# First attention with stationary values in 32-column tiles, third attention with its residual ahead of the sums

## The chip, the core and the metric

The kernel runs on one core of a Trainium2 chip. A core has TensorE (PE; its weight loads are shown apart as PEld), VectorE (DVE), ScalarE (ACT), GpSimd (POOL), SyncE (SP) and DMA queues. Each engine works through its own queue in order and waits on semaphores. The metric is the device time of one execution in microseconds; less is better.

## The reference, cut

Eight layers follow each other on 2 x 1024 tokens of 256 features, all in float32: four attentions, each with a feed-forward layer behind it. The change touches the first attention (16 heads of 16) and the third (16 heads of 64), both over 154 context rows.

```python
x = x + tanh(g_xattn[0]) * L0_xattn(layernorm(x), ctx_1024, ...)
...
x = x + tanh(g_xattn[2]) * L2_xattn(layernorm(x), ctx_1024, mask, ...)

def L0_xattn(x, y, ...):                      # H = 16, D = 16
    q = layernorm_per_head(x @ Wq.T + bq) * D ** -0.5
    k, v = layernorm_per_head(keys of y), values of y
    attn = softmax(einsum('bhnd,bhmd->bhnm', q, k))
    out = einsum('bhnm,bhmd->bhnd', attn, v)  # heads side by side
    return out @ Wproj.T + bproj

def L2_xattn(x, context, mask, ...):          # H = 16, D = 64
    sim = where(mask, einsum('bhid,bhjd->bhij', q, k) * D ** -0.5, -max)
    out = einsum('bhij,bhjd->bhid', softmax(sim), v)
    return out @ Wout.T + b_out
```

## The kernel before

Tokens go through an attention in 16 tiles of 128 (`T`). The 154 context rows are split into 128 and a rest of 26 (`ML`), called left. The order on every engine is written out by hand, one block of code an engine; a wait blocks all that stands behind it in that engine's queue.

**First attention** (`layer0_attention`). A preparation (`layer0_prepare`, a block of its own that ends with a barrier of all engines) makes queries, keys and values. Its last DVE work multiplies the left values by a mask into four block-diagonal matrices (`vl`, L1025) and fills their column of ones (L1027). In the main block a tile takes these steps:

- PE: scores of the next tile into banks 0 to 3 (L708) and left scores into bank 4 (L715). DVE: maxima and differences of the next tile.
- ACT: exponentials in place in `p` (`exps`, L786).
- PE: 20 transposes (`turn`, L730 and L733) through banks 5 and 6; ACT empties them into `pt` (`evacuate`, L794).
- PE: values (`values`, L759). The turned exponentials of a head are the stationary operand, 56 columns of the values move, and the outputs lie in bank 7 as tokens x 17 columns a head; the 17th is the sum of the exponentials. The left heads follow four at a time (L765). Between the two groups stands `turn_out` of the tile before (L740).
- DVE: `normalise` divides by the sums into `osb` (L844, L848). PE: `turn_out` transposes `osb`, ACT copies it to `ot` (`finish`, L800), PE multiplies with the projection's weights (`project`, L746). DVE: `residual` adds to x and takes statistics (L855 to L860).

Normalise works on tile t, turn_out, finish, project and residual on tile t - 1.

**Third attention** (`layer2_attention`). Here the values are stationary already, in 64-column tiles (L2245, left L2250), and DVE normalises the exponentials ahead of the transposes: `normalise` sums (L2353), inverts (L2355) and multiplies (L2357). PE makes queries three tiles ahead in two halves (L2211), scores two ahead (L2224), transposes (L2236), the projection of the tile before (L2258) and the values. Queries, transposes and the projection's result y take turns on banks 4 and 5 in the fixed order `trips`; the second half of the queries reuses the bank of y two tiles before, which DVE's `residual` frees (L2363). On DVE an iteration is maxima of t + 2, normalise of t + 1, residual of t - 1. The GpSimd queue holds the copy of the left exponentials (L2388) and the end of the layer norm (L887 to L894), which waits for the residual's statistics. A preparation inside the norm ahead of it makes a zero-padded repeat of the left context rows on DVE (L2093, L2097).

## Time and profile before

| what | us |
|---|---|
| median of 3 runs | 2568.26 (2567.99 to 2568.89) |
| the profiled execution, its own time | 2567.8 |
| its span in the trace | 2566.0 |
| busy in the span: PE / DVE / ACT / POOL | 1967.8 / 1286.6 / 764.4 / 301.5 |
| first attention, main block, from its first scores to its last turned output | 92.95 to 273.98 |
| third attention, main block, from its first queries to its last statistics | 1597.56 to 1892.39 |

Busy shares are means over eight unlike layers, so the two attentions are read by themselves: the stretch tells which engine has the least slack, the timeline which wait ends last. A line of the timeline merges like instructions; float32 matrix multiplications are two records a call, transposes one. PEld rows give the pace of PE, since the ends of PE rows are modelled.

### The profile page before, as it was taken

The numbers are of one execution on the slowest core, as the hardware profiler recorded it, in microseconds if no ns is written. First come the engines' busy times: TensorE is split into PE (matmuls) and PEld (weight loads), VectorE is DVE, ScalarE is ACT, GpSimd is POOL, SyncE is SP. The second block draws the span as 40 slices with busy tenths as digits, with TensorE's granted clock in tenths as the row PEclk, the third lists the DMA queues.
The fourth block names the chain that finished last, engine by engine and source line by source line (L and its number), as shares of the span: only waits on it lengthen the run. The fifth ranks groups of instructions, "written<-read, shape, count | busy, mean of one in ns | idle before, by whom it ended". The sixth has DMA issues, their size and how long they took to land. (4 is left out here: it accounts for less than half of the span.)

```text
span 2566.0 us, 33608 instructions
## 1 busy us (share of the span) xinstructions
PE 1967.8 (77%) x11648; PEld 1470.2 (57%) x11648; DVE 1286.6 (50%) x2457; ACT 764.4 (30%) x1820; POOL 301.5 (12%) x463
## 2 busy tenths in 40 slices
PE   5699699976999955099999995888860299995544
PEld 2488555543333435089999983777740288884422
DVE  5777322225677765022222225767738545445567
ACT  2355111102333321023233222655520033332343
POOL 0211001110111000511111104011110000000000
PEclk9799799988999976599999997999985599997867
DMA  2100000000000020768778743000000112110100
GB/s 81 62 1 1 20 18 0 0 0 5 0 1 0 1 80 4 275 225 311 295 298 312 295 191 96 5 1 2 1 1 0 54 50 83 46 70 6 34 0 33
DMA packets 48096, 189.76 MB, mean 74 GB/s; under 512 B 5747, under 2 KB 31707, under 8 KB 36844
## 3 DMA queue, kind: packets, MB, share of 16 engines
q0 software_dynamic: 14304, 131.08, 13.5%
q1 hardware_dynamic: 33684, 57.23, 6.4%
q8 instruction: 68, 1.11, 0.2%
q14 instruction: 40, 0.33, 0.0%
HBM read 171.72 MB, written 16.58 MB: 73 GB/s over the span
## 5 line engine op out<-in xcount | busy, mean ns | idle before, releaser
L1958 PEld LDWEIGHTS bank<-weights_b,expert_weights 128*128 128x128 f32 x2496 | 326.4, 193 | 16.2 <-issue 1.7
L1958 PE MATMUL bank<-weights_b,expert_weights 128*128 128x128 f32 x2496 | 331.4, 276 | 1.1 <-ACT weights_b L1989 1.1
L2018 DVE TENSOR_TENSOR weights_b<-weights_b,bank 128x128 f32<-128x128 f32 x312 | 89.5, 287 | 357.4 <-ACT weights_b L2000 354.4
L2000 ACT ACTIVATE weights_b<-bank 128x128 f32<-128x128 f32 x312 | 86.6, 278 | 293.8 <-PE bank L1958 290.5
L1123 PE MATMUL bank<-xn_feat,weights_b 128*128 x320 | 148.2, 607 | 3.9 <-DVEq L1257 3.9
L1968 PE MATMUL bank<-xn_feat,weights_b 128*128 128x256 f32 x416 | 126.5, 386 | 7.8 <-DVE weights_b L2018 7.6
L1147 DVE TENSOR_TENSOR hidden<-silu,bank 128x512 f32<-128x512 f32 x40 | 27.5, 687 | 159.2 <-ACT silu L1141 158.2
L1123 PEld LDWEIGHTS bank<-xn_feat,weights_b 128*128 128x128 f32 x320 | 62.4, 196 | 66.8 <-issue 64.7
L2309 ACT ACTIVATE p_l<-p_l,least_l 128x154 f32<-128x154 f32 x256 | 82.1, 410 | 56.6 <-DVE least_l L2348 56.6
L1390 PE MATMUL bank<-xn_feat,weights_a 128*128 128x512 f32 x192 | 92.4, 604 | 5.7 <-DVE slot_attn L1512 5.7
L267 PE MATMUL bank<-ident,xn_tok 128*128 128x128 f32 x128 | 23.3, 367 | 87.0 <-DVE xn_tok L244 87.0
L1133 PE MATMUL bank<-weights_b,hidden 128*128 128x256 f32 x320 | 82.1, 404 | 8.7 <-DVE hidden L1151 8.7
L2339 DVE TENSOR_TENSOR p_l<-bank,normed_again_then_keys 128x462 f32<-128x462 f32 (+1 forms) x96 | 50.0, 578 | 75.1 <-PE bank L2224 75.1
L1141 ACT ACTIVATE silu<-bank 128x512 f32<-128x512 f32 x40 | 23.9, 597 | 211.9 <-PE bank L1125 174.6
L1744 POOL DMA_INDIRECT expert_weights<-in_L_gate_up,expert_rows x39 | 36.9, 947 | 415.5 <-PE bank L1958 336.3
L2449 PE MATMUL bank<-ident,place_rows 16*128 16x16 f32 x8 | 1.0, 265 | 107.0 <-DVE place_rows L2487 107.0
L2211 PE MATMUL bank<-xn_feat,weights_a 128*128 128x128 f32 x512 | 64.0, 280 | 17.4 <-DVE x_tok L2363 15.7
L1133 PEld LDWEIGHTS bank<-weights_b,hidden 128*128 128x128 f32 x320 | 60.5, 197 | 27.2 <-issue 19.4
L1908 PE MATMUL bank<-ident,weights_b 128*128 128x128 f32 x78 | 15.2, 277 | 78.3 <-DMA weights_b<-sorted_x 78.3
L267 PEld LDWEIGHTS bank<-ident,xn_tok 128*128 128x128 f32 x128 | 22.3, 198 | 87.8 <-DVE xn_tok L244 87.8
L2211 PEld LDWEIGHTS bank<-xn_feat,weights_a 128*128 128x128 f32 x512 | 59.1, 192 | 22.1 <-DVE x_tok L2363 17.8
L1968 PEld LDWEIGHTS bank<-xn_feat,weights_b 128*128 128x128 f32 x416 | 63.3, 192 | 11.9 <-issue 11.9
(472 smaller groups left out, 4226.6 us busy)
## 6 DMA issues: line engine op xcount, KB each, us to landing
weights_b<-in_L_gates SPq DMA_DIRECT2D x8, 2048.0 KB, 8.2
sorted_x<-weights_b SPq DMA_DIRECT2D x1, 4992.0 KB, 16.3
weights_b<-sorted_x SPq DMA_DIRECT2D x39, 128.0 KB, 8.9
sorted_y<-weights_b SPq DMA_DIRECT2D x39, 128.0 KB, 8.1
weights_a<-place_rows_wide SPq DMA_DIRECT2D x8, 512.0 KB, 3.6
x_tok<-in_x SPq DMA_DIRECT2D x1, 2048.0 KB
out_x<-x_tok SPq DMA_DIRECT2D x4, 512.0 KB, 2.9
consts<-in_consts SPq DMA_DIRECT2D x1, 1344.0 KB
```

Source lines behind the costliest of these rows:

```text
L267: mm = pe.transpose(c.banks[j][:, q * P:(q + 1) * P], dst[:, t * D + k * P:t * D + (k + 1) * P], c.ident[:, :])
L1123: mm = pe.matmul(c.banks[bank[p]][:, :], w(k), rhs(k), start=(k == 0), stop=(k == KD - 1))
L1133: mm = pe.matmul(c.banks[banks[tt // 2]][:, tt % 2 * D:(tt % 2 + 1) * D], hT[:, tt * P:(tt + 1) * P], wd, start=first and tt % 2 == 0, sto ...
L1390: pe.matmul(c.banks[bank][:, :], whh[:, k, cols[i]], sl(k, n), start=(k == 0), stop=False)
L1744: pool.indirect_dma_start(wexp[:, q % RING, :], None, c.dram["L1_gate_up"], bass.IndirectOffsetOnAxis(ap=erow[:, q:q + 1], axis=0)).then_i ...
L1958: mm = pe.matmul(c.banks[m % 4][:, j * SG:(j + 1) * SG], w[:, o:o + P], xsT[:, p, k, :], start=(k == 0), stop=(k == KD - 1), skip_group_ch ...
L1968: pe.matmul(c.banks[YB_[p]][:, 0:D], hT[:, m % 4, :], wdown[p][:, m * D:(m + 1) * D], start=(m == 0), stop=(m == EB - 1)).then_inc(s["down ...
L2000: act.activation(sg[:, m % 4, :], c.banks[m % 4][:, 0:SG], ACT.Silu).then_inc(s["silu_done"], 1)
L2018: dve.tensor_tensor(hT[:, m % 4, :], sg[:, m % 4, :], c.banks[m % 4][:, SG:2 * SG], ALU.mult).then_inc(s["h_ready"], 1)
L2211: mm = pe.matmul(turn_bank(("q", t, h))[:, n * P:(n + 1) * P], wq[:, k, (4 * h + n) * P:(4 * h + n + 1) * P], c.xnT[:, k, t * P:(t + 1) * ...
L2309: e = act.activation(v, v, ACT.Exp, bias=least[:, t % 2, n:n + 1])
L2339: dve.tensor_tensor(heads(p[:, t % RING, :, :], e, js), score_bank(t, g, e)[:, 0:len(js) * M].rearrange("p (j n) -> p j n", n=M), mb[:, t ...
```

## The change

In the first attention the values become the stationary operand, 32 columns wide (16 values, the ones, 15 zeros), and the turned exponentials move, 128 columns. Four heads go into the four column tiles of the array and into 32 partitions each of bank 7; the left part uses row tiles too, so the exponentials of the left rows are padded from 26 to 32 and zeroed once by GpSimd, and each head's left values lie on the rows of its tile. The outputs then lie by feature: ACT copies them (`outputs`), PE transposes them back into bank 7 (`back`), and DVE divides there. `turn_out` moves from between the two value groups to ahead of both, `normalise` to the front of DVE's next iteration. The rows of the projection's weights are permuted on the host to the new order of heads.

The left values are now laid out by eight ACT copies in the preparation; the four DVE instructions go. For their rows the repeat `ctxR` of the setup is padded to 128 columns, and the third attention's preparation uses it in place of the one it made on DVE. In the third attention's loop on DVE, residual of t - 1 goes ahead of normalise of t + 1.

```diff
-        self.ctxR = sb(ctx, "ctx_last_repeated", [P, KD, B, 4 * ML])
+        self.ctxR = sb(ctx, "ctx_last_repeated", [P, KD, B, P])
...
+            pool.memset(c.ctxR[:, :, :, :], 0.0)
...
-                    pool.tensor_copy(c.ctxR[:, k, b, :].rearrange("p (r m) -> p r m", r=4),
+                    pool.tensor_copy(c.ctxR[:, k, b, :].rearrange("p (r m) -> p r m", r=4)[:, :, 0:ML],
...
+VALUE_COLS = 32
...
-        vl = c.sb(ctx, "l0_values_left", [P, B, 4, 4, 17])
+        vl = c.sb(ctx, "l0_values_left", [P, B, 4, VALUE_COLS])
...
-        p = c.sb(ctx, "p_l0", [P, 2, 16 * M])
+        p = c.sb(ctx, "p_l0", [P, 2, 16 * (P + 32)])
...
+        of = c.sb(ctx, "outputs_by_feature_l0", [P, 4, P])
...
-            return p[:, t % 2, 16 * P:16 * M].rearrange("p (h n) -> p h n", h=16)
+            return p[:, t % 2, 16 * P:16 * (P + 32)].rearrange("p (r k e n) -> p r k e n", r=4, k=KD, e=2)[:, :, :, :, 0:ML]
...
-                                src = p[:, t % 2, 16 * P + q * 4 * ML:16 * P + (q + 1) * 4 * ML]
-                                mm = pe.transpose(c.banks[TU[0]][0:4 * ML, q * P:(q + 1) * P], src, c.ident[:, :])
+                                src = p[:, t % 2, (16 + q) * P:(17 + q) * P]
+                                mm = pe.transpose(c.banks[TU[0]][:, q * P:(q + 1) * P], src, c.ident[:, :])
...
                     for n in range(16):
-                        r, k, e = n // 4, n // 2 % 2, n % 2
-                        h = 8 * k + 2 * r + e
-                        if n % 4 == 0:
+                        r, i = n // 4, n % 4
+                        h = 8 * (i // 2) + 2 * r + i % 2
+                        if i == 0:
                             pe.wait_ge(s["p_evac"], 5 * t + r + 1)
-                        pe.matmul(c.banks[OB0][:, h * 17:h * 17 + VALUE_COLS], pt[:, n, :], vm[:, b, h, :],
-                                  start=(n == 0), stop=False, skip_group_check=True)
-                    if t:
-                        turn_out(t - 1)
+                        pe.matmul(c.banks[OB0][32 * i:32 * i + 32, r * P:(r + 1) * P], vm[:, b, h, :], pt[:, n, :],
+                                  start=(r == 0), stop=False, skip_group_check=True)
                     pe.wait_ge(s["p_evac"], 5 * t + 5)
-                    for g in range(4):
-                        mm = pe.matmul(c.banks[OB0][:, g * 68:(g + 1) * 68], pt[0:4 * ML, 16 + g, :], vl[0:4 * ML, b, g, :, :],
+                    for n in range(16):
+                        r, i = n // 4, n % 4
+                        rows_ = slice(32 * i, 32 * i + ML)
+                        mm = pe.matmul(c.banks[OB0][32 * i:32 * i + 32, r * P:(r + 1) * P], vl[rows_, b, r, :], pt[rows_, 16 + r, :],
                                        start=False, stop=True, skip_group_check=True)
                     mm.then_inc(s["o_ready"], 1)
 
+                def back(t):
+                    pe.wait_ge(s["o_evac"], t + 1)
+                    for r in range(4):
+                        mm = pe.transpose(c.banks[OB0][:, r * P:(r + 1) * P], of[:, r, :], c.ident[:, :])
+                    mm.then_inc(s["o_back"], 1)
+
                 scores(0)
                 for t in range(T):
+                    if t:
+                        back(t - 1)
                     if t + 1 < T:
                         scores(t + 1)
                     turn(t)
+                    if t:
+                        turn_out(t - 1)
                     values(t)
                     if t:
                         project(t - 1)
+                back(T - 1)
                 turn_out(T - 1)
                 project(T - 1)
...
-                        v = p[:, t % 2, r * 512:(r + 1) * 512 if r < 4 else 16 * M]
+                        if r == 4 and t < 2:
+                            act.wait_ge(s["left_zeroed"], 1)
+                        v = p[:, t % 2, r * 512:(r + 1) * 512] if r < 4 else left(t)
                         act.activation(v, v, ACT.Exp).then_inc(s["exped"], 1)
...
-                        r = P if j < 4 else 4 * ML
-                        act.activation(pt[0:r, 4 * j:4 * j + 4, :], c.banks[TU[j % 2]][0:r, :], ACT.Copy).then_inc(s["p_evac"], 1)
+                        act.activation(pt[:, 4 * j:4 * j + 4, :], c.banks[TU[j % 2]][:, :], ACT.Copy).then_inc(s["p_evac"], 1)
+
+                def outputs(t):
+                    act.wait_ge(s["o_ready"], t + 1)
+                    if t:
+                        act.wait_ge(s["o_back"], t)
+                    act.activation(of[:, :, :], c.banks[OB0][:, :], ACT.Copy).then_inc(s["o_evac"], 1)
...
                     evacuate(t)
                     if t:
                         finish(t - 1)
+                    outputs(t)
                     if t + 1 < T:
                         exps(t + 1)
                 finish(T - 1)
...
-                    dve.wait_ge(s["o_ready"], t + 1)
-                    o = c.banks[OB0][:, 0:16 * 17].rearrange("p (h d) -> p h d", d=17)
+                    dve.wait_ge(s["o_back"], t + 1)
+                    o = c.banks[OB0][:, :].rearrange("p (n d) -> p n d", d=32)
...
                 for t in range(T):
+                    if t:
+                        normalise(t - 1)
                     if t + 1 < T:
                         maxima(t + 1)
                         subtract(t + 1)
                     if t:
                         residual(t - 1)
-                    normalise(t)
+                normalise(T - 1)
                 residual(T - 1)
...
             def _(pool):
+                for i in range(2):
+                    z = pool.memset(p[:, i, 16 * P:16 * (P + 32)].rearrange("p (n m) -> p n m", m=32)[:, :, ML:32], 0.0)
+                z.then_inc(s["left_zeroed"], 1)
...
-                    r = P if job[0] == "values" else 104
                     for k in range(KD):
-                        lhs = c.ctxT[:, k, b * M:b * M + P] if r == P else c.ctxR[:, k, b, :]
-                        pe.matmul(out[0:r, 0:D], lhs, wv[:, k, :], start=(k == 0), stop=False)
-                    mm = pe.matmul(out[0:r, 0:D], c.ones[0:1, 0:r], c.vrow("bv"), start=False, stop=True)
+                        lhs = c.ctxT[:, k, b * M:b * M + P] if job[0] == "values" else c.ctxR[:, k, b, :]
+                        pe.matmul(out[:, 0:D], lhs, wv[:, k, :], start=(k == 0), stop=False)
+                    mm = pe.matmul(out[:, 0:D], c.ones[0:1, :], c.vrow("bv"), start=False, stop=True)
...
-            for n, job in enumerate(jobs[:-2]):
+            for n, job in enumerate(jobs):
...
+                else:
+                    for i in range(4):
+                        rows_ = slice(32 * i, 32 * i + 32)
+                        act.activation(vl[rows_, job[1], :, 0:16],
+                                       src[rows_, 0:D].rearrange("p (k r e d) -> p k r e d", k=KD, r=4, e=2)[:, i // 2, :, i % 2, :],
+                                       ACT.Copy)
...
-            mask = c.const("left16")[0:104, :].rearrange("p (j d) -> p j d", j=4)
-            for b in range(B):
-                dve.wait_ge(s["job"], at[("last", b)] + 1)
-                dve.tensor_tensor(vl[0:104, b, :, :, 0:16], bank[("last", b)][0:104, 0:D].rearrange("p (g j d) -> p g j d", g=4, j=4),
-                                  mask.unsqueeze(1).broadcast_to([104, 4, 4, 16]), ALU.mult).then_inc(s["values_done"], 1)
-                dve.tensor_copy(vl[0:104, b, :, :, 16], mask[:, :, 0].unsqueeze(1).broadcast_to([104, 4, 4])).then_inc(s["values_done"], 1)
...
+            pool.memset(vl[:, :, :, 17:VALUE_COLS], 0.0)
+            pool.memset(vl[:, :, :, 16], 1.0)
...
-        dve.memset(c.wb[:, 0:KD * B * P], 0.0).then_inc(s["zeroed"], 1)
-        dve.wait_ge(s["zeroed"], 1)
-        for k in range(KD):
-            for b in range(B):
-                dve.tensor_copy(last[:, k, b, :].rearrange("p (r m) -> p r m", r=4)[:, :, 0:ML],
-                                c.ctxT[:, k, b * M + P:(b + 1) * M].unsqueeze(1).broadcast_to([P, 4, ML])).then_inc(s["last_ready"], 1)
...
-            if n == 4:
-                pe.wait_ge(s["last_ready"], KD * B)
             for k in range(KD):
-                lhs = c.ctxT[:, k, b * M:b * M + P] if n < 4 else last[:, k, b, :]
+                lhs = c.ctxT[:, k, b * M:b * M + P] if n < 4 else c.ctxR[:, k, b, :]
...
                 for t in range(T):
                     if t + 2 < T:
                         maxima(t + 2)
+                    if t:
+                        residual(t - 1)
                     if t + 1 < T:
                         normalise(t + 1)
-                    if t:
-                        residual(t - 1)
                 residual(T - 1)
```

PE in the first attention, one tile before (`p_l` exponentials, `pt_l` the same turned, `osb_l` divided outputs, `ot_l` the same turned):

```order
L730 MATMUL bank<-ident,p_l 128x128 x16
L733 MATMUL bank<-ident,p_l 104x128 x4
L759 MATMUL bank<-l_values,pt_l 128x56 x16
L740 MATMUL bank<-ident,osb_l 128x128 x2
L765 MATMUL bank<-l_values_left,pt_l 128x68 x4
L746 MATMUL bank<-weights_a,ot_l 128x256 x2
L708 MATMUL bank<-l_keys,xn_feat 128x256 x8
```

The same engine and place in the changed kernel:

```order
L732 MATMUL bank<-ident,p_l 128x128 x16
L735 MATMUL bank<-ident,p_l 128x128 x4
L742 MATMUL bank<-ident,osb_l 128x128 x2
L761 MATMUL bank<-pt_l,l_values 32x128 x16
L767 MATMUL bank<-pt_l,l_values_left 32x128 x16
L748 MATMUL bank<-weights_a,ot_l 128x256 x2
L774 MATMUL bank<-ident,outputs_by_feature_l 128x128 x4
L710 MATMUL bank<-l_keys,xn_feat 128x256 x8
```

Turning the outputs of the tile before has moved ahead of both value groups, and four transposes back stand between projection and scores.

ACT in the first attention, from one tile's evictions to the next tile's exponentials, before:

```order
L794 ACTIVATE pt_l<-bank 128x512 x4
L794 ACTIVATE pt_l<-bank 104x512
L800 ACTIVATE ot_l<-bank 128x256
L786 ACTIVATE p_l<-p_l 128x512 x4
L786 ACTIVATE p_l<-p_l 128x416
```

And in the changed kernel:

```order
L808 ACTIVATE pt_l<-bank 128x512 x5
L820 ACTIVATE ot_l<-bank 128x256
L814 ACTIVATE outputs_by_feature_l<-bank 128x512
L801 ACTIVATE p_l<-p_l 128x512 x4
L801 ACTIVATE p_l<-p_l 128x16x26
```

The copy of this tile's outputs now stands ahead of the next tile's exponentials.

DVE in the third attention, one iteration before:

```order
L2348 TENSOR_SCALAR least_l<-most_l 128x16
L2353 TENSOR_REDUCE total_l<-p_l 128x16
L2355 RECIPROCAL rsum_l<-total_l 128x16
L2357 TENSOR_TENSOR p_l<-p_l,rsum_l 128x2464
L2363 SCALAR_TENSOR_TENSOR x_tok<-bank,tanh_gates,x_tok 128x256
L2366 BN_STATS stats<-x_tok 128x6
L2368 BN_AGGR stats<-stats 128x2
```

And in the changed kernel:

```order
L2365 TENSOR_SCALAR least_l<-most_l 128x16
L2380 SCALAR_TENSOR_TENSOR x_tok<-bank,tanh_gates,x_tok 128x256
L2383 BN_STATS stats<-x_tok 128x6
L2385 BN_AGGR stats<-stats 128x2
L2370 TENSOR_REDUCE total_l<-p_l 128x16
L2372 RECIPROCAL rsum_l<-total_l 128x16
L2374 TENSOR_TENSOR p_l<-p_l,rsum_l 128x2464
```

The residual and its statistics have moved from behind the sums of the next tile to ahead of them.

## Rows read from the trace of the kernel before

**Rows 1.** The page, its first line.

```profile
span 2566.0 us, 33608 instructions
```

**Rows 2.** Stretches: length, busy us of PE, PEld, DVE, ACT, POOL, PEclk, DMA.

```profile
134.09:208.67 74.58, 71.03 (x604) 61.80 (x603) 54.36 (x119) 39.68 (x78) 13.81 (x28) 1.00 0.01 1
...
1637.00:1855.00 218.00, 192.25 (x1980) 162.89 (x1978) 155.91 (x173) 124.69 (x313) 38.86 (x74) 1.00 0.01 1
```

**Rows 3.** Timeline, one first-attention tile: start, length, engine, line, [idle <-releaser].

```profile
134.09 0.74 PEld L708 LDWEIGHTS bank<-l_keys,xn_feat 32*128 32x128 f32 x16 [0.33 <-issue]
...
135.80 0.97 PEld L730 LDWEIGHTS bank<-ident,p_l 128*128 128x128 f32 x8
...
139.04 3.65 PEld L759 LDWEIGHTS bank<-l_values,pt_l 128*128 128x128 f32 x32
...
139.35 0.60 ACT L794 ACTIVATE pt_l<-bank 104x512 f32<-104x512 f32 x1 [0.24 <-PE bank L733]
...
142.55 0.27 PEld L740 LDWEIGHTS bank<-ident,osb_l 128*128 128x128 f32 x2
...
142.79 0.97 PEld L765 LDWEIGHTS bank<-l_values_left,pt_l 104*128 104x128 f32 x8
...
143.38 2.61 ACT L786 ACTIVATE p_l<-p_l 128x512 f32<-128x512 f32 x5
...
143.68 0.73 PEld L746 LDWEIGHTS bank<-weights_a,ot_l 128*128 128x128 f32 x4
...
144.75 0.74 PEld L708 LDWEIGHTS bank<-l_keys,xn_feat 32*128 32x128 f32 x16 [0.33 <-issue]
```

**Rows 4.** Timeline, last tile of the first attention, PE weight loads.

```profile
263.23 0.86 PEld L730 LDWEIGHTS bank<-ident,p_l 128*128 128x128 f32 x8 [1.63 <-ACT p_l L786]
...
273.98 0.20 PEld L740 LDWEIGHTS bank<-ident,osb_l 128*128 128x128 f32 x2 [2.26 <-DVE osb_l L848]
```

**Rows 5.** Timeline, a tile of the third attention, PE and DVE.

```profile
1679.44 3.72 PE L2258 MATMUL bank<-weights_a,normed_again_then_keys 128*128 128x256 f32 x16
...
1683.09 1.73 PEld L2245 LDWEIGHTS bank<-pt_l,weights_b 128*64 128x64 f32 x32 [0.33 <-issue]
...
1683.29 2.71 DVE L2353 TENSOR_REDUCE total_l<-p_l 128x16 f32<-128x2464 f32 x1
...
1684.99 0.86 PEld L2250 LDWEIGHTS bank<-pt_l,weights_b 26*64 26x64 f32 x32 [0.17 <-issue]
...
1686.02 1.86 PEld L2211 LDWEIGHTS bank<-xn_feat,weights_a 128*128 128x128 f32 x16 [0.17 <-issue]
...
1688.97 0.48 DVE L2363 SCALAR_TENSOR_TENSOR x_tok<-bank,tanh_gates,x_tok 128x256 f32<-128x256 f32 x1
...
1689.50 1.86 PEld L2211 LDWEIGHTS bank<-xn_feat,weights_a 128*128 128x128 f32 x16 [1.62 <-DVE x_tok L2363]
...
1689.94 0.18 DVE L2368 BATCH_NORM_AGGREGATE stats<-stats 128x2 f32<-128x6 f32 x1
...
1693.26 0.86 PEld L2236 LDWEIGHTS bank<-ident,p_l 128*128 128x128 f32 x8 [0.16 <-issue]
...
1703.84 1.86 PEld L2211 LDWEIGHTS bank<-xn_feat,weights_a 128*128 128x128 f32 x16 [0.17 <-issue]
```

**Rows 6.** Table of waits, 1600 to 1920 us: total, times, longest.

```profile
PEld bank L2211 <- DVE x_tok L2363: 17.8, 11, 1.6
```

**Rows 7.** Timeline, end of the first attention's preparation, DVE.

```profile
90.73 0.65 DVE L1019 TENSOR_TENSOR l_keys_left<-normed_k,consts 128x208 f32<-128x208 f32 x2
...
92.04 0.17 DVE L1027 COPY l_values_left<-consts 104x16 f32<-104x16 f32 x1
```

**Rows 8.** Timeline, third attention: transposes of tiles 0, 14 and 15.

```profile
1624.74 1.31 PEld L2236 LDWEIGHTS bank<-ident,p_l 128*128 128x128 f32 x8 [4.55 <-DVE p_l L2357]
...
1865.09 0.85 PEld L2236 LDWEIGHTS bank<-ident,p_l 128*128 128x128 f32 x8 [2.41 <-DVE p_l L2357]
...
1875.95 0.86 PEld L2236 LDWEIGHTS bank<-ident,p_l 128*128 128x128 f32 x8 [0.17 <-issue]
```

More of the change, by code:

```diff
@@ L678, in layer0_attention @@
         rsum = c.sb(ctx, "rsum_l0", [P, 16])
+        of = c.sb(ctx, "outputs_by_feature_l0", [P, 4, P])
         osb = c.sb(ctx, "osb_l0", [P, D])
         ot = c.sb(ctx, "ot_l0", [P, KD, P])
-        s = Sems(c, "scores maxed most_ready subbed exped turned p_evac o_ready summed osb_ready o_turned ot_evac "
+        s = Sems(c, "left_zeroed scores maxed most_ready subbed exped turned p_evac o_ready o_evac o_back summed osb_ready o_turned ot_evac "
                     "y_ready y_free bias_added stat aggr eps_added rstd centred xn_ready")
@@ L835, in subtract @@
                         m = most[:, t % 2, :].rearrange("p (r k e) -> p k r e", r=4, k=KD)[:, k]
-                        ins = dve.tensor_tensor(left(t)[:, 8 * k:8 * k + 8, :].rearrange("p (r e) n -> p r e n", e=2),
+                        ins = dve.tensor_tensor(left(t)[:, :, k, :, :],
                                                 c.banks[LB][:, k * 8 * ML:(k + 1) * 8 * ML].rearrange("p (r e n) -> p r e n", r=4, e=2),
@@ L904, in layer0_prepare @@
     kn = c.sb(ctx, "normed_k", [P, KD, B * M])
-    s = Sems(c, "weights_ready job evac squared inverted scaled normed blocks values_done")
+    s = Sems(c, "weights_ready job evac squared inverted scaled normed blocks")
     chunks = [(1, c.ctxT[:, :, :], B * M, kn[:, :, :])]
@@ L2048, in add_rows @@
                                      op0=ALU.mult, op1=ALU.add).then_inc(s["y_free"], 1)
-        norm_and_turn(c, c.x, c.xn, add_rows, names="mask_loaded zeroed last_ready mask_made job v_evac k_evac weighed " + " ".join(f"rows{n}" for n in range(T // 2)), others=fetch)
+        norm_and_turn(c, c.x, c.xn, add_rows, names="mask_loaded mask_made job v_evac k_evac weighed " + " ".join(f"rows{n}" for n in range(T // 2)), others=fetch)
 L2X = Heads(H=16, DH=64, NK=M, HG=4, QB=8, masked=True)
@@ L2084, in layer2_prepare @@
     m01 = h.spare[:, KD * W:(KD + 1) * W]
-    last = c.wb[:, 0:KD * B * P].rearrange("p (k b n) -> p k b n", k=KD, b=B)
     @block.sync
@@ L3367, in layouts @@
         "L0_xattn_Wq": i["L0_xattn_Wq"], "L0_xattn_Wkv": i["L0_xattn_Wkv"],
-        "L0_WvT": i["L0_xattn_Wkv"][D:].T, "L0_WprojT": i["L0_xattn_Wproj"].T,
+        "L0_WvT": i["L0_xattn_Wkv"][D:].T, "L0_WprojT": i["L0_xattn_Wproj"].T.reshape(KD, 4, 2, 16, D).transpose(1, 0, 2, 3, 4).reshape(D, D),
     }
```

1 line of the change is left out of this document (removed).

## Prediction

> **What bounds the kernel now.** The page gives the size [rows 1], and the stretches of the two attentions show what kind of bound each has [rows 2]. In both, TensorE (PE) is the engine with the least slack: in the first it is busy 71.03 of 74.58 us at full granted clock (1.00, the 2.4 GHz level), VectorE (DVE) 54.36, ScalarE (ACT) 39.68; in the third 192.25 of 218.00, DVE 155.91.
>
> The order of time of one tile of the first attention shows no pause on PE but drains of a fraction of a microsecond [rows 3]. By the starts of its weight loads the tile divides into scores 1.71 (134.09 to 135.80), turning the exponentials 3.24 (to 139.04), values 3.51 (to 142.55), turning the outputs 0.24, left values 0.89, projection 1.07: 10.66 us. Sixteen tiles run like this, the last too: from its first transposes to its last turned output 10.75 us [rows 4].
>
> In the third attention PE waits once a tile: the second half of the queries, ready at 1686.02 + 1.86 = 1687.88, starts at 1689.50 behind 1.62 us of idle that DVE's residual (L2363) ends [rows 5]. It stands in the table of waits 11 times, 17.8 us [rows 6]. DVE reaches the residual late because the sums stand ahead of it: they start at 1683.29 and last 5.68 us, although the projection it needs had ended at 1679.44 + 3.72 = 1683.16 [rows 5].
>
> **First attention, what leaves and what comes.** Values and left values leave: 3.51 + 0.89 = 4.40 us of PE a tile. In their place stand 16 calls with 32 stationary columns and 128 moving columns, and 16 with 26 rows besides; one call is two records (4 calls of L765 are x8). No row has 32-column tiles. The nearest are the third attention's 64-column ones: L2245 (128 rows) 1.90 us for 32 records with its drain, L2250 (26 rows, more tiles side by side) 1.03 [rows 5]. Half the columns mean half the load and four tiles in place of two, so I take L2250's pace for both: 1.03 + 1.03. The upper end is L2245's 1.90 for each; the lower is half the pace, 0.5 each, since L2250 may be held by its 64 columns.
>
> Each change of tiling drains the array: 0.17 ahead of L2250 [rows 5]; three more of them (to values, to left values, to the projection) are 0.51. The four transposes back cost 0.97 / 8 x 4 = 0.49 [rows 3]. The drain ahead of the scores falls from 0.33 (behind wide matmuls) to 0.17. Turning the outputs now stands ahead of the values and waits until ACT has emptied the fourth bank: that eviction ended at 139.35 - 0.24 = 139.11, so PE starts at 139.20 instead of 139.04, 0.16 more; before, the values covered this. PE then needs 10.66 - 4.40 + 2.06 + 0.51 + 0.49 - 0.16 + 0.16 = 9.32 us.
>
> The added wait is on ACT: its copy of the outputs waits for the left values, and behind it in ACT's queue stand the next tile's exponentials, for which PE's next transposes wait. This loop, from the first transposes: 3.40 to turning the outputs, 0.24, 0.17 + 1.03 values, 0.17 + 1.03 left values, 0.30 until ACT sees them (139.35 against 139.04), copy 0.60, exponentials 2.61, 0.10 back to PE [rows 3]: 9.65. That is over PE's 9.32, so ACT's loop sets the pace and a gain of 10.66 - 9.65 = 1.01 a tile. The projection and transposes back run beneath copy and exponentials. DVE's 54.36 / 74.58 x 10.66 = 7.8 us a tile [rows 2] fits with its division moved to the front of the loop body. I count 15 tiles, the first (lower clock, filling) at nothing: 15.2 us. In the last tile copy and transposes back lie beside projection and residual of the tile before it.
>
> The preparation ends with four DVE instructions on the left values, behind the left keys that end at 90.73 + 0.65 = 91.38, until 92.04 + 0.17 = 92.21 [rows 7]; ACT does that work as eight small copies while DVE is still normalising, so 0.8 us go. Memsets and the smaller repeat buffer run on GpSimd beside DMA and PE: nothing; uncovered they would be under 1 us. First attention: 16.0.
>
> At one place a rule speaks against this. L2250 writes from row tiles 0 and 1 into one bank, at different partitions, and still passes a record every 0.032 us, though one such record streams 128 columns, which alone takes 0.97 / 8 = 0.12 [rows 3, 5]; so row tiles on one bank did run side by side. The Trainium skill, "TensorEngine Tiling (Array Packing)", Restrictions and Gotchas, says that different row tiles cannot use the same PSUM bank at once. The new left values do that with four row tiles. By the row the left group costs 1.03 and the sum stays; by the rule it is the third rival below, 2584 us. The trace bears against the rule so far.
>
> **Third attention.** With the residual ahead of the sums, DVE starts it at 1683.29, the bank is free before 1684, and PE finds it free at 1687.88. The tile falls from 17.82 (1686.02 to 1703.84) to 16.20. Nothing else is late: residual and statistics take 1.15 (1688.97 to 1690.12), the sums then end at 1690.12, where the residual ended, and the transposes that need them would start at 1693.26 - 1.62 = 1691.64 [rows 5]. DVE's 155.91 / 218.00 x 17.82 = 12.7 us fit into 16.2 [rows 2]. GpSimd's copy of the left exponentials, queued behind the normalising of the tile before, comes earlier, since the statistics do. Gain: 17.8.
>
> The end gives some back. Without queries nothing waits for the residual, and the last sums now stand behind the residual of tile 13, thus behind its projection. From the transposes of tile 14 to those of tile 15 it was 1875.95 - 1865.09 = 10.86 [rows 8]; now 3.24 transposes + 3.65 projection (1679.44 to 1683.09) + 1.15 + 5.68 + 0.1 = 13.8, so 2.95 more. Tiles 13 and 14 have their sums up to 1.15 later, partly paid by the earlier left exponentials: 0.5. PE stands idle about 4 us twice there; after 4.55 us of idle eight transposes took 1.31 instead of 0.86 [rows 5, 8], so the clock may fall to its lower level: 0 to 1.5, I take 0.65. Net 17.8 - 4.1 = 13.7. The repeat made once in the setup in place of DVE's memset and copies saves nothing: DVE waited for other data behind it.
>
> **The sum.** 16.0 + 13.7 = 29.7. The profiled execution took 2567.8 (span 2566.0), so 2538.1; the median of the runs shown is 0.5 above it: 2538.5 us.
>
> **Rivals.** First, the narrow tiles run at L2245's pace, because 128 rows of weights must go in each time: 2 x 0.87 us a tile if both groups do, 0.87 if only the full-row ones. ACT's loop lengthens by as much; 0.87 x 15 = 13 gives 2551.5. For it: L2245 has the same rows; against: half the columns. Second, the third attention gains nothing, since a later normalising replaces the late residual: if the sums ended over 1.5 us later than worked out, PE would wait at the transposes by what it saved. Then 2538.5 + 13.7 = 2552. Against it: the row that DVE idles at the start of a tile, which the 12.7 of 17.82 busy shows. Third, slower than before: the left values' row tiles take turns on the one bank. 32 x 0.12 = 3.9 in place of 1.03 is 2.85 a tile, 16 tiles 45.6: 2584. It turns the whole change into a loss once the left values need more than 1.03 + 29.7 / 16 = 2.9 us. Against it stands L2250's pace, on pairs of row tiles only.
>
> **How the numbers follow.** Forecast 0.72, own range 2530 (half the pace: 0.5 a tile) to 2546. Slow narrow tiles 0.13, no gain in the third attention 0.07, taking turns 0.05, several of these together, near no change, 0.03. The range that leaves out no more than two in ten goes from 2530 to 2553. A measurement of this kernel tells 0.2%, some 5 us, from no change: faster 0.92, same 0.03, slower 0.05.
>
> **What would show it.** In the changed kernel: about 9.6 us from one tile's first transposes to the next in the first attention, with PE waiting there 0.2 to 0.4 us for ACT's exponentials; each group of 32 narrow records about 1.0 us; the third attention's tiles 16.2 us apart without the wait for the residual, and a gap of some 4 us ahead of the last two sets of transposes. A left group over 1.9 us, a tile over 10.66, or a PE wait of over 1 us for the normalised exponentials in the middle of the third attention would make it wrong.

## The result and the profile after

The changed kernel takes 2527.84 us (median of 4 runs, 2527.06 to 2527.94) where the kernel before, on the same chip, took 2568.12: ratio 0.9841, 95% interval 0.9825 to 0.9856. A second comparison (e8 below) gave 2531.07 against 2565.94, 0.9864 (0.9844 to 0.9884). The forecast of 2538.5 had the sign right and the size wrong: 40.3 us less instead of 29.7. The time lies 2.2 under the range that began at 2530; that of the second comparison lies 1.1 inside it.

The page's first line and the two stretches that answer to [rows 1, 2] (seven tiles of the first attention, nearly eleven of the third; columns as there):

```profile
span 2525.3 us, 34541 instructions
...
121.94:185.00 63.06, 59.50 (x800) 45.53 (x798) 54.35 (x120) 43.12 (x84) 13.80 (x28) 1.00 0.01 2
1626.15:1803.00 176.85, 171.91 (x1792) 147.98 (x1792) 138.18 (x155) 109.00 (x275) 34.59 (x67) 1.00 0.01 2
```

Seven tiles of the first attention now take 63.06 instead of 74.58 us, at the same granted clock (1.00): 9.01 a tile, not 9.65. One of them, the timeline that answers to [rows 3] (PE's weight loads, ACT's copy of the outputs and exponentials):

```profile
221.06 0.88 PEld L732 LDWEIGHTS bank<-ident,p_l 128*128 128x128 f32 x8
...
224.38 0.20 PEld L742 LDWEIGHTS bank<-ident,osb_l 128*128 128x128 f32 x2
...
224.75 0.81 PEld L761 LDWEIGHTS bank<-pt_l,l_values 128*32 128x32 f32 x32 [0.17 <-issue]
...
225.76 0.81 PEld L767 LDWEIGHTS bank<-pt_l,l_values_left 26*32 26x32 f32 x32 [0.20 <-issue]
...
226.76 0.73 PEld L748 LDWEIGHTS bank<-weights_a,ot_l 128*128 128x128 f32 x4 [0.20 <-issue]
...
226.90 0.60 ACT L814 ACTIVATE outputs_by_feature_l<-bank 128x512 f32<-128x512 f32 x1 [1.51 <-PE bank L767]
227.40 2.62 ACT L801 ACTIVATE p_l<-p_l 128x512 f32<-128x512 f32 x5
227.55 0.54 PEld L774 LDWEIGHTS bank<-ident,outputs_by_feature_l 128*128 128x128 f32 x4
...
228.26 0.74 PEld L710 LDWEIGHTS bank<-l_keys,xn_feat 32*128 32x128 f32 x16 [0.17 <-issue]
...
229.34 0.65 PEld L717 LDWEIGHTS bank<-l_keys_left,xn_feat 128*128 128x128 f32 x4 [0.33 <-issue]
...
230.07 0.88 PEld L732 LDWEIGHTS bank<-ident,p_l 128*128 128x128 f32 x8
```

The two groups of 32 narrow records (L761, L767) take 0.81 each, 25 ns a record, whether the stationary tile has 128 rows or 26, and each is followed by 0.20 of drain. The next tile's transposes follow the left keys' scores without a wait that the profile shows (0.08 after their last load), and just as the exponentials end (227.40 + 2.62 = 230.02).

In the third attention the wait of [rows 6] is gone from the table of waits, and tiles follow each other after 16.13 us (17.82 before, [rows 5]). The two halves of the queries now run as one group without a pause (timeline):

```profile
1626.15 3.65 PEld L2228 LDWEIGHTS bank<-xn_feat,weights_a 128*128 128x128 f32 x32 [0.17 <-issue]
...
1642.28 3.65 PEld L2228 LDWEIGHTS bank<-xn_feat,weights_a 128*128 128x128 f32 x32 [0.17 <-issue]
```

The end is slower. The transposes of tiles 13, 14 and 15 and the last residual, in answer to [rows 8]:

```profile
1807.68 0.86 PEld L2253 LDWEIGHTS bank<-ident,p_l 128*128 128x128 f32 x8 [2.52 <-DVE p_l L2374]
...
1823.59 1.57 PEld L2253 LDWEIGHTS bank<-ident,p_l 128*128 128x128 f32 x8 [4.30 <-DVE p_l L2374]
...
1828.12 4.01 PEld L2275 LDWEIGHTS bank<-weights_a,normed_again_then_keys 128*128 128x128 f32 x16 [0.20 <-issue]
...
1832.57 0.48 DVE L2380 SCALAR_TENSOR_TENSOR x_tok<-bank,tanh_gates,x_tok 128x256 f32<-128x256 f32 x1 [9.03 <-PE bank L2275]
...
1833.65 2.69 DVE L2370 TENSOR_REDUCE total_l<-p_l 128x16 f32<-128x2464 f32 x1
...
1839.44 1.28 PEld L2253 LDWEIGHTS bank<-ident,p_l 128*128 128x128 f32 x8 [4.22 <-DVE p_l L2374]
...
1855.28 0.48 DVE L2380 SCALAR_TENSOR_TENSOR x_tok<-bank,tanh_gates,x_tok 128x256 f32<-128x256 f32 x1 [6.69 <-PE bank L2275]
```

Before the last two sets of transposes PE stands idle for 4.30 and 4.22 us, and what it does behind such a pause is slow (eight transposes 1.57 instead of 0.86, projection 4.01 instead of 3.32): 15.85 us from tile 14 to tile 15, where it was 10.86.

The whole span in four stretches, for every kernel that ran; A ends where the transposes behind the first attention (L190) start, B at the third attention's first queries, C at the start of its last residual, D at the end. A and C hold the changed loops; B ends with the third attention's preparation, which is changed in a small part; D is the same code everywhere.

| kernel | A | B | C | D | median us | ratio to before (95%) |
|---|---|---|---|---|---|---|
| before | 280.4 | 1317.2 | 293.7 | 674.8 | 2568.1 | 1 |
| changed | 254.7 | 1318.7 | 281.9 | 670.0 | 2527.8 | 0.9841 (0.9825 to 0.9856) |
| e1, third only | 281.6 | 1318.6 | 281.9 | 673.6 | 2555.7 | 0.9956 (0.9941 to 0.9970) |
| e2, first only | 255.1 | 1318.9 | 293.8 | 671.8 | 2543.4 | 0.9916 (0.9901 to 0.9930) |
| e3, old end | 255.4 | 1319.4 | 275.4 | 671.9 | 2524.8 | 0.9839 (0.9824 to 0.9854) |
| e4, left twice | 269.7 | 1318.5 | 281.9 | 675.3 | 2544.1 | 0.9915 (0.9899 to 0.9931) |
| e5, loop cut | 252.4 | 1317.9 | 281.9 | 673.6 | 2526.9 | 0.9851 (0.9834 to 0.9868) |
| e6, drain saved | 269.1 | 1318.4 | 281.9 | 673.5 | 2544.4 | 0.9916 (0.9899 to 0.9933) |
| e7, end split | 255.4 | 1318.9 | 277.6 | 674.4 | 2527.6 | 0.9851 (0.9834 to 0.9868) |
| e8, changed again | 255.3 | 1319.6 | 281.9 | 675.4 | 2531.1 | 0.9864 (0.9844 to 0.9884) |
| e9, combined | 252.4 | 1317.9 | 275.4 | 673.3 | 2519.3 | 0.9803 (0.9785 to 0.9822) |
| e10, drain again | 256.3 | 1318.6 | 275.5 | 669.6 | 2523.2 | 0.9822 (0.9804 to 0.9839) |
| e11, busy end | 255.4 | 1316.4 | 281.9 | 670.0 | 2528.1 | 0.9840 (0.9822 to 0.9858) |

Where its code is the same, A repeats within 1.2 us and C within 0.2. D scatters over 6 us (669.6 to 675.4). B scatters over 3 (1316.4 to 1319.6), and the two kernels with the old preparation in it, 1317.2 before and 1318.6 in e1, lie within that: the smaller preparation shows no gain. The first profile's 40.7 us are 25.7 in A, 11.7 in C, 4.8 in D, less 1.5 in B; what belongs to the change is 37.4, or 2530.4 from the profiled 2567.8, and the rest is scatter: e8 takes the same A and C within 0.7 us and a D of 675.4. On which side of the range's lower end, 2530, a median falls is thus a matter of that scatter; that the forecast was 8 us too high is not.

### The profile page after: what moved, and what is told of

Same layout as the page of the kernel before. It is cut to its first block and busy times, and to the rows that moved or that the text cites. A ratio compares the mean times of both kernels' runs of the same rounds, so it can differ in the third digit from the quotient of the medians.

```text
span 2525.3 us, 34541 instructions
## 1 busy us (share of the span) xinstructions
PE 1939.4 (77%) x12096; PEld 1431.6 (57%) x12096; DVE 1284.4 (51%) x2448; ACT 774.5 (31%) x1844; POOL 302.1 (12%) x468
## 3 DMA queue, kind: packets, MB, share of 16 engines
q0 software_dynamic: 14304, 131.08, 13.7%
## 5 line engine op out<-in xcount | busy, mean ns | idle before, releaser
L2026 ACT ACTIVATE weights_b<-bank 128x128 f32<-128x128 f32 x312 | 86.6, 278 | 293.8 <-PE bank L1984 290.4
L1416 PEld LDWEIGHTS bank<-xn_feat,weights_a 128*128 128x128 f32 x192 | 36.5, 193 | 53.9 <-issue 47.4
L1994 PE MATMUL bank<-weights_b 128*128 128x256 f32 x208 | 63.1, 385 | 2.1 <-DVE weights_b L2044 0.3
```

The lines of the kernel that those rows point to most:

```text
L1416: pe.matmul(c.banks[bank][:, :], whh[:, k, cols[i]], sl(k, n), start=(k == 0), stop=False)
L1994: pe.matmul(c.banks[YB_[p]][:, 0:D], hT[:, m % 4, :], wdown[p][:, m * D:(m + 1) * D], start=(m == 0), stop=(m == EB - 1)).then_inc(s["down ...
L2026: act.activation(sg[:, m % 4, :], c.banks[m % 4][:, 0:SG], ACT.Silu).then_inc(s["silu_done"], 1)
```

## The experiments

The kernels ran in three groups (e1 to e4, e5 to e8, e9 to e11), each with its own runs of the kernel before beside it: 2565.99, 2565.94 and 2572.2 us.

**One half of the change at a time.** e1 is the kernel before with the new order on DVE; e2 the changed kernel with the old.

```diff
                     if t + 2 < T:
                         maxima(t + 2)
+                    if t:
+                        residual(t - 1)
                     if t + 1 < T:
                         normalise(t + 1)
-                    if t:
-                        residual(t - 1)
                 residual(T - 1)
```

This is the edit of e1; e2 makes the reverse one in the changed kernel.

> The kernel before with one part of the change alone: in the third attention DVE takes the residual ahead of the sums. By the prediction's sum: 17.8 of wait goes, 4.1 comes back at the end, so 13.7 less, about 2554.4 us. By the changed kernel's trace (first queries to last residual 293.67 before, 281.98 after): 11.7 less, about 2556.4, the tiles 16.1 apart and the last two sets of transposes some 15.9 apart instead of 10.9. If the 4.8 us that the changed kernel gains behind the third attention follow from this part, 2551.6; if they are a matter of when the granted clock happens to fall, the stretch behind the third attention stays as it is within 1.5 us or moves without order.

> The changed kernel with the third attention's order put back, so that the first attention and its preparation alone are changed. By the prediction's sum: 16.0 less than before, 2552.1 us, tiles 9.65 apart. By the changed kernel's trace: tiles 9.0 apart, 24.2 less when the third attention starts, 2543.9. If the granted clock in the layers behind adds its 4.8 here too, 2539.1.

e1: 2555.68, 10.3 less; C falls by 11.7, as in the changed kernel. e2: 2543.37, 22.6 less; A falls by 25.3 and C stays. So A and C are independent, the third attention is worth 11.7 and not 13.7, the first over 25 and not 16.0. D is 673.6 and 671.8: the 4.8 of the first profile follow from neither half alone.

**The end of the third attention.** e3 keeps the new order while queries are left and takes the sums first in the last three rounds.

```diff
-                    if t:
+                    if t and t + 3 < T:
                         residual(t - 1)
                     if t + 1 < T:
                         normalise(t + 1)
+                    if t + 3 >= T:
+                        residual(t - 1)
```

> The changed kernel, but for the last three rounds of the third attention, in which there are no queries left to wait for the residual, DVE takes the sums ahead of the residual as before. If the end gives back what the prediction says (2.95 + 0.5 + 0.65), 4.1 us less than the changed kernel: 2523.7. By its trace (15.85 between the last two sets of transposes instead of 10.86, and 2.52 and 4.30 of idle ahead of the two sets before) 5 to 6 less: 2522. If the end is held by something else (the chain of exponentials, the lower clock), no change: 2527.8.

C is 275.4, 6.6 less. By the timeline of e3 the last two sets are 10.86 apart again:

```profile
1824.02 3.43 PE L2253 MATMUL bank<-ident,p_l 128*128 128x128 f32 x16 [3.02 <-DVE p_l L2374]
...
1834.88 1.09 PE L2253 MATMUL bank<-ident,p_l 128*128 128x128 f32 x8
```

The median, 2524.77, is 3 less than the changed kernel's first and 6 less than its second: the stretch settles it, the medians alone would not. The end gave back more than the 4.1 predicted.

e7 went further: the sums of tile 14 stand inside the maxima of tile 15, where DVE had been idle, and the old order starts one round sooner.

```diff
                     for g in range(G):
+                        if between and g == G - 1:
+                            between()
...
+                    late = t + 4 >= T
+                    split = t + 3 == T
                     if t + 2 < T:
-                        maxima(t + 2)
-                    if t:
+                        maxima(t + 2, (lambda: normalise(t + 1)) if split else None)
+                    if t and not late:
                         residual(t - 1)
-                    if t + 1 < T:
+                    if t + 1 < T and not split:
                         normalise(t + 1)
+                    if late:
+                        residual(t - 1)
```

> The changed kernel with the end of the third attention taken apart further: from round 12 on DVE takes the sums ahead of the residual, and in round 13 the sums of tile 14 stand between the first four additions and the rest of the maxima of tile 15, where DVE had stood idle for 3.2 us (from 1811.28 to 1814.46 in the trace of the run with the old order at the end). If that idle time is what the transposes of tile 14 wait for, first queries to last residual falls from 281.98 to 271 to 273, 9 to 11 less than the changed kernel, about 2518. If the exponentials of tile 15, which then start 2.6 later, are waited for in their turn, it stays at 275.4 or above: 2521 or more.

C is 277.6, above the 275.4 of e3: the expectation's second branch. The timeline of e7, PE and ACT:

```profile
1820.61 0.42 PEld L2253 LDWEIGHTS bank<-ident,p_l 128*128 128x128 f32 x4 [0.87 <-DVE x_tok L2382]
1826.82 1.57 PEld L2253 LDWEIGHTS bank<-ident,p_l 128*128 128x128 f32 x8 [5.79 <-ACT pt_l L2312]
...
1820.21 5.13 ACT L2326 ACTIVATE p_l<-p_l,least_l 128x154 f32<-128x154 f32 x16 [7.49 <-DVE least_l L2367]
```

PE starts tile 14 early, but the exponentials of tile 15, now late, stand ahead of the evictions of tile 14 in ACT's queue: the pause moves from ahead of the transposes into them.

**The price of a narrow group.**

```diff
-                    for n in range(16):
-                        r, i = n // 4, n % 4
+                    for n in range(32):
+                        r, i = n // 4 % 4, n % 4
...
-                                       start=False, stop=True, skip_group_check=True)
+                                       start=False, stop=(n >= 16), skip_group_check=True)
```

> The changed kernel with the 16 calls on the left values issued twice in each tile of the first attention, so that the left keys are counted twice in output and sum. The price of a group of 32 narrow records where nothing covers it: by the changed trace 32 records of 25 ns, 0.81 us, without another drain: 16 x 0.81 = 13.0, so 2540.8 us. By the prediction's terms (1.03 and a drain of 0.17) 1.20 a tile: 19.2, 2547.0. If neither TensorE nor ScalarE's loop sets the pace of the tile (another bound holds the 9.0), under 5 us: below 2533.

2544.13: 16.3 more than the changed kernel's first median, 13.1 more than its second, and A is 14.4 to 15.0 longer, 0.9 a tile. The timeline of e4, one tile's left values and the projections before and behind it:

```profile
229.99 0.73 PEld L748 LDWEIGHTS bank<-weights_a,ot_l 128*128 128x128 f32 x4 [0.20 <-issue]
...
238.00 1.68 PEld L767 LDWEIGHTS bank<-pt_l,l_values_left 26*32 26x32 f32 x64 [0.20 <-issue]
239.88 0.73 PEld L748 LDWEIGHTS bank<-weights_a,ot_l 128*128 128x128 f32 x4 [0.20 <-issue]
```

The tile grows from 9.01 to 9.89: the second group costs 0.87 and no drain. That is nearer to 0.81 than to the 1.20 of the prediction's terms. And nothing hides it: there was no slack in the tile.

**Who sets the tile's pace.** e5 takes ACT's copy out of the loop.

```diff
                 scores(0)
+                scores(1)
                 for t in range(T):
-                    if t:
-                        back(t - 1)
-                    if t + 1 < T:
-                        scores(t + 1)
                     turn(t)
...
                     if t:
                         project(t - 1)
-                back(T - 1)
+                    if t + 2 < T:
+                        scores(t + 2)
+                    back(t)
...
                     if t:
                         finish(t - 1)
-                    outputs(t)
                     if t + 1 < T:
                         exps(t + 1)
+                    outputs(t)
...
                 for t in range(T):
+                    if t + 1 < T:
+                        maxima(t + 1)
                     if t:
                         normalise(t - 1)
                     if t + 1 < T:
-                        maxima(t + 1)
                         subtract(t + 1)
```

> The changed kernel with ScalarE's loop of the first attention opened: the next tile's exponentials stand ahead of the copy of the outputs, the transposes back behind the next scores, the division between DVE's maxima and subtraction; TensorE's work is the same. In the changed trace TensorE's own loads and drains and ScalarE's loop come to the same 9.0 us a tile. If TensorE sets the pace, the tiles stay 8.9 to 9.0 apart and the time within 2 us of the changed kernel's, 2527. If ScalarE's loop sets it, as the prediction said, and TensorE has the slack of its sum (9.32 against 9.65, 0.33 a tile), 5 us less: 2522. If the division, now behind the maxima, holds TensorE, more than 9.2 a tile: 2531 or more.

The timeline of e5, transposes, exponentials, the scores behind the projection and the next transposes:

```profile
220.38 0.91 PEld L732 LDWEIGHTS bank<-ident,p_l 128*128 128x128 f32 x8
...
224.63 2.62 ACT L800 ACTIVATE p_l<-p_l 128x512 f32<-128x512 f32 x5
...
227.18 0.74 PEld L710 LDWEIGHTS bank<-l_keys,xn_feat 32*128 32x128 f32 x16 [0.33 <-issue]
...
229.40 0.91 PEld L732 LDWEIGHTS bank<-ident,p_l 128*128 128x128 f32 x8
```

The exponentials now end at 227.25, 2.15 before PE wants them, and the tile is still 9.02: in e5 TensorE sets the pace, by its own work, its drains and two short waits for ACT's evictions between the transposes (0.54 and 0.44). Its order has a drain of 0.33 ahead of the scores (L710) where the changed kernel has 0.17, so for the changed kernel itself the run shows that ACT's loop and TensorE's end within 0.2 us of each other, and not which of them ends last. The 2.9 us that A is shorter than in e8 lie at the two ends of the attention and not in the loop. The median, 2526.86, is 4.2 under e8 of the same group; the remaining 1.3 are within the scatter of B and D.

**A drain less.** e6 is e5 with `scores(t + 2)` ahead of `project(t - 1)`.

> As the run before it, with the next scores placed right behind the left values instead of behind the projection: no work is removed, but TensorE changes its tiling once less in a tile (values, left values, scores, then full width). If a change of tiling costs the 0.20 us of idle that stands ahead of the projection in the changed trace, and TensorE sets the pace, the tile falls to 8.8, 3 us less than the run before it. If the drain is only moved to another place (0.33 ahead of the left keys' scores in place of 0.17), or ScalarE or DVE now holds the tile, no change.

It is 17.5 us slower than e5: 10.25 a tile. DVE's residual (L875), which stands ahead of the next maxima in DVE's queue, waits for a projection that now comes later:

```profile
233.77 0.48 DVE L875 SCALAR_TENSOR_TENSOR x_tok<-bank,tanh_gates,x_tok 128x256 f32<-128x256 f32 x1 [2.44 <-PE bank L748]
```

e10 is e9 with the same order on PE as e6, and takes the residual two tiles late, between the maxima.

> As the run before it, with the next scores right behind the left values, and DVE's residual two tiles late, between the maxima of the four banks and that of the left keys, so that DVE's queue no longer waits for the projection ahead of the next maxima, as it did in the first try (2.44 us a tile). The same work on TensorE with one change of tiling less. If a change costs the 0.17 to 0.20 us that stands in the traces and TensorE sets the pace: tiles 8.8 instead of 9.0 apart, 3 us less than the run before it. If another loop holds the tile, 9.0 or more.

It is 3.9 us slower than e9, 9.23 a tile; with the residual out of the way of the maxima, 1.0 of e6's 1.2 us a tile is gone. The drain ahead of the projection is gone too, but the second group of transposes waits for the residual, which frees its bank, and the turning of the outputs, which waits for the evictions of these transposes, starts 3.76 us behind the first transposes instead of 3.36 in e9 (timeline of e10):

```profile
223.22 0.47 PEld L732 LDWEIGHTS bank<-ident,p_l 128*128 128x128 f32 x4
...
224.23 0.86 PEld L732 LDWEIGHTS bank<-ident,p_l 128*128 128x128 f32 x8 [0.55 <-DVE x_tok L877]
...
226.98 0.20 PEld L742 LDWEIGHTS bank<-ident,osb_l 128*128 128x128 f32 x2 [0.50 <-issue]
```

Whether 0.17 a tile can be had this way stays open; both tries paid for it with a wait.

**The scatter, and the clock.** e8 is the changed kernel once more.

> The changed kernel itself once more, beside these, for the differences between executions. The stretches of the two attentions (last transposes of the first attention's end 25.9 earlier than before, first queries to last residual 282.0) come out the same within 0.5 us by every theory. If the 4.2 us that the changed kernel's first profile loses in the router behind the first attention and the 4 that it gains in the fourth layer are properties of the changed kernel, they come again (39.1 from the transposes to the experts, 256.0 in the fourth layer); if they are the granted clock of one execution, they don't.

A and C come again, D does not (675.4 against 670.0): the gain behind the third attention belonged to one execution. The router behind the first attention is as slow as in the first profile, 39.1 us from L190 to the experts. But this does not belong to the change either: e1, with the old first attention, took 38.4 where the kernel before took 34.9, and e4, e5, e6 and e9, with the new one, took 35.8 to 35.9. e11 fills PE's idle time ahead of the router.

```diff
+                def idle_work(n):
+                    for i in range(n):
+                        pe.transpose(c.banks[SB[i % 4]][:, 0:P], c.ident[:, :], c.ident[:, :])
+
                 back(T - 1)
+                pe.wait_ge(s["subbed"], 5 * T)
+                idle_work(10)
                 turn_out(T - 1)
                 project(T - 1)
+                idle_work(30)
```

> The changed kernel with 40 transposes of the unit matrix into banks that are free, 10 ahead of the last turning of the outputs in the first attention and 30 behind its last projection, where TensorE stands idle for 1.4 and 4.4 us; nothing reads them. From the transposes behind the attention to the experts the changed kernel takes 39.1 in each of its traces, TensorE at 0.59 of its clock, where the kernel before took 34.9 at 0.65 and 38.5 in its two traces. If the level of the clock in this stretch follows from the idle time at the attention's end, the stretch falls below 36 and the time by 3 to 4 us. If the clock falls in spite of the work, 39 and no change; if it falls while the 40 transposes run, they delay the next ones, by up to 3 us.

Transposes and router of the changed kernel, then of e11, then of the kernel before (timeline, PE; PEq L103 is PE's sequencer at a barrier of all engines):

```profile
254.66 6.00 PE L190 MATMUL bank<-ident,xn_tok 128*128 128x128 f32 x32 [4.40 <-PEq L103]
262.09 13.13 PE L1135 MATMUL bank<-weights_b,xn_feat 128*128 128x16 f32 x64 [1.43 <-PEq L103]
...
255.38 3.68 PE L190 MATMUL bank<-ident,xn_tok 128*128 128x128 f32 x32 [1.12 <-PEq L103]
260.49 13.12 PE L1142 MATMUL bank<-weights_b,xn_feat 128*128 128x16 f32 x64 [1.43 <-PEq L103]
...
280.41 5.25 PE L190 MATMUL bank<-ident,xn_tok 128*128 128x128 f32 x32 [4.38 <-PEq L103]
287.08 10.74 PE L1109 MATMUL bank<-weights_b,xn_feat 128*128 128x16 f32 x64 [1.43 <-PEq L103]
```

Work in the gap brings the transposes from 6.00 to 3.68, but the router still takes 13.12: the granted clock falls to 0.5 within its first us. From L190 to the experts it is 36.7 instead of 39.0, 2.3 less and not 3 to 4. The median (2528.13) can't tell 2 us, and what sets when the clock rises and falls around the router stays open.

**Both improvements.** e9 is e5 and e3 together.

> The changed kernel with both steps that measured less: ScalarE's loop of the first attention opened (from the first transposes of tile 0 to the transposes behind the attention 148.5 in that run's trace, 151.0 in the changed kernel's) and the old order in the last three rounds of the third attention (275.4 against 282.0). If the two are independent, both stretches come again, 2.5 and 6.6 less: 9 less than the changed kernel's two medians (2527.8 and 2531.1), 2519 to 2522. If the end of one only moves where the granted clock falls later, less than 5 us: 2523 or more.

2519.31, 0.9803 (0.9785 to 0.9822), with A 252.4 and C 275.4 as in the runs alone. It is the fastest of all: 8.5 us under the changed kernel's first median, 11.8 under its second. In its own group e11, which is the changed kernel but for the idle work, took 8.8 more.

## Why the prediction was wrong in size

**The first attention's loop: two drains counted twice, and the wrong loop as its bound.** This is the step that failed. The prediction took a narrow group at 1.03, "L2250's pace", and then added 0.17 for the drain behind each. But 1.03 is the distance from L2250's start to the next start (1684.99 to 1686.02 in [rows 5]), 0.86 of loads and the 0.17 of drain that stands in the next row's bracket: the drain was in it. From the end of turning the outputs (224.58) to the projection (226.76) it is 2.18 in the timeline above, 0.17 + 0.81 + 0.20 + 0.81 + 0.20, where the prediction put 2.06 + 0.51 = 2.57. Of the 0.39 between them 0.34 are the two drains; the loads are a little shorter than L2250's (0.81 for 0.86), the drains a little longer (0.20 for 0.17). The same 0.38 went into ACT's loop, which also got 0.60 for a copy that the next instruction follows after 0.50, 0.10 for the way back to PE, now 0.05, and 3.40 + 0.24 for the transposes and the turning of the outputs, now 3.32 + 0.20. With these, ACT's loop is 3.32 + 0.20 + 2.32 + 0.50 + 2.62 + 0.05 = 9.01 instead of 9.65; PE's own steps, none of which waits for ACT's exponentials, add up to the same 9.01 instead of 9.32. So the two end together, and the forecast that ACT sets the pace with 0.2 to 0.4 of waiting on PE was wrong too: there is no such wait (0.08 at most), and e5, where ACT is done 2.15 early, keeps the pace.

The fourteen intervals from the second tile's transposes to the last's shrink by 22.6, 1.62 each and not 1.01. The first interval gives 0.7, where the prediction put nothing, and the last tile 1.6 (17.2 to 15.6 from its transposes to those behind the attention). The preparation, for which the prediction took 0.8, lets the first left scores start 0.2 to 1.0 earlier (95.0 before, 94.0 to 94.8 in the kernels with the new part); in the first profile the first transposes start 0.8 earlier. Together that is the 25.7 of A against 16.0. The errors of A and C have opposite signs, 9.7 too little and 2.0 too much, so the total came out nearer than its larger part.

**The range** had a slip in it. The working gives each of the two narrow groups a lower price of 0.5 instead of 1.03; that is 1.06 a tile, 15.9 in 15 tiles, and would put the lower end at 2522.6. The range took 0.5 a tile, about one group's worth, and ended at 2530. With its own prices it would have held both medians, but only by an allowance for a faster pace. The drains and ACT's small steps, which carried most of the miss, had no bound downwards.

**The third attention's loop: right.** Tiles 16.13 apart (predicted 16.20); the wait of [rows 6] is gone; no wait for the normalised exponentials takes its place in the middle. 11 x 1.69 = 18.6 instead of 17.8.

**Its end: mechanism right, size short.** Predicted 2.95 + 0.5 + 0.65 = 4.1; it is 6.9. From tile 12 to 13 the transposes are 14.71 apart instead of 13.66, from 13 to 14 15.91 instead of 15.62, together 1.3 for the predicted 0.5. From 14 to 15 they are 15.85 apart instead of 10.86, 5.0 for the predicted 2.95 + 0.65. The sum had 13.82 there without the clock, 2.0 too little: the transposes took 4.53 instead of 3.24, and from the projection's start to the residual it was 4.45 (1828.12 to 1832.57) instead of 3.65. At the higher level, one tile earlier, that step took 3.86, so 0.2 of the 2.0 is not the clock's. The last tile adds 0.6. The upper bound of the clock's term, 1.5, was itself too low: its row [rows 8] shows transposes, and the projection behind them was slower too. e3 gives 6.6 of it back.

**Rivals.** None of the three came. The narrow tiles did not go at L2245's pace: 25 ns a record, against 54 for L2245 (1.73 / 32) and 27 for L2250. The late normalising cost nothing in the loop. The row tiles on one bank did not take turns: 32 records of 26 rows from four row tiles into bank 7 take the same 0.81 as L761, which uses all rows, and 64 of them 1.68. The Trainium skill, "TensorEngine Tiling (Array Packing)", Restrictions and Gotchas, which says that different row tiles cannot use one bank at once, does not hold here. The Trainium skill, "PSUM — Partial Sum Buffer", PSUM bank collisions raise a hardware error, quotes the same rule and sets a finer one beside it that it calls measured: two writes of TensorE from different row tiles collide in the same bank and the same group of 32 partitions. Here each row tile writes a group of its own, and the pace agrees with the finer rule.

**Unchanged code.** The prediction put nothing on B and D; 3.3 of the first profile's 40.7 us lie there, and the other traces show them to be scatter.

## What to carry to other kernels

When a group is priced by the distance from its start to the next start, the drain and the latency behind it are already in it; add nothing for them, and add up every loop from starts alone. When two loops come out within a few tenths of each other, call neither the bound, and let the range have both. Take the ends of a range through the same sum as its middle, with every group that a price stands for. A reordering that helps while there is work to hide it should be ended where that work ends: the old order in the last three rounds was worth 6.6 us.

## What the runs showed of the hardware

- A record with 32 stationary columns follows the last after 25 ns, with 128 rows or with 26, in four row tiles side by side; with 64 columns and 128 rows it was 54. A change of the tiling stands as 0.17 to 0.33 us of idle on PE (L761, L767, L748, L710 and L717 above).
- At the third attention's end, with pauses of 2.5, 4.3 and 4.2 us, TensorE ran at its lower level in part: eight transposes took 1.28 to 1.57 instead of 0.86, and the granted clock was 0.86 from tile 13's transposes to the last residual (1807 to 1856 us). The kernel before, with pauses of at most 2.4, had 0.96 over the same work (1849 to 1891).
- The same router work, 64 records, took 10.14 to 13.24 us in the traces, by how long the granted clock stood at 1.00 within it: 10.74 before and 13.10 in e1, behind the same first attention. Two executions of one kernel, the changed one, differ by 5.4 us in D (670.0 and 675.4).
